# Windowed attention layers: where queries are normalised, how the mask is added, and how the softmax is exponentiated and summed

**Trace summary.** One profiled execution on the slowest core, in us unless ns is written; L12 is line 12 of the kernel. 1 busy time (PEld: TensorE's weight loads), 2 busy tenths in 40 slices (PEclk: granted clock), 3 DMA queues, 4 the chain that ended last, 5 costly groups with the idle time before them and its releaser, 6 DMA issues. The chain is left out here.

```text
span 710.7 us, 15996 instructions; the slowest of 8 cores (698.0 to 710.7 us)
## 1 busy us (share of the span) xinstructions
PE 627.1 (88%) x5727; PEld 354.0 (50%) x5727; DVE 536.4 (75%) x1118; ACT 448.0 (63%) x894; POOL 388.4 (55%) x359
## 2 busy tenths in 40 slices
PE   3727999999998987689997899999999999999985
PEld 2402233333332323256665556766666666666664
DVE  5646477787774766798886888889888888998862
ACT  4601366676664664356766767777777777777761
POOL 5500000222020032687885989789788887977840
PEclk9955599999996999999999999999999999999996
DMA  6633122324442220365233452454352464433210
GB/s 132 163 103 104 50 84 84 107 84 136 138 158 85 76 94 20 75 197 126 62 76 128 122 121 60 132 172 117 92 184 62 105 178 109 119 92 85 67 31 11
DMA packets 56614, 73.56 MB, mean 104 GB/s; under 512 B 11604, under 2 KB 37208, under 8 KB 55756
## 3 DMA queue, kind: packets, MB, share of 16 engines
q1 hardware_dynamic: 55184, 71.67, 36.7%
q10 hardware_dynamic: 840, 0.84, 0.4%
q0 software_dynamic: 512, 0.02, 0.0%
HBM read 54.80 MB, written 17.56 MB: 102 GB/s over the span
## 5 line engine op out<-in xcount | busy, mean ns | idle before, releaser
L1806 ACT ACTIVATE probs<-exp_ps 128x448 f32<-128x448 f32 x256 | 128.3, 545 | 106.1 <-PE exp_ps L1742 60.6
L1818 DVE TENSOR_REDUCE maxima<-max_ps 128x1 f32<-128x1024 f32 x112 | 134.7, 1216 | 69.1 <-PE max_ps L1710 41.0
L989 POOL TENSOR_TENSOR rn<-ss,minus_half 128x8 f32<-128x8 f32 x78 | 130.0, 1676 | 23.9 <-DVE ss L790 21.4
L996 POOL TENSOR_TENSOR t<-t 128x512 f32<-128x512 f32 x78 | 99.4, 1275 | 42.5 <-DVE t L817 41.8
L1905 POOL DMA_DIRECT2D qst<-mrow x16 | 8.6, 538 | 192.3 <-DVE mrow L1839 192.3
L1740 PE MATMUL exp_ps<-qst,kst 85*128 85x448 bf16 x256 | 83.4, 382 | 4.5 <-DMA qst<-mrow 3.6
L441 PE MATMUL proj_ps<-wqkv,xs 128*128 128x512 f32 x156 | 81.6, 606 | 2.9 <-DVE t L817 2.1
L1755 PE MATMUL acc_ps<-probs,vst 128*9 128x448 f32 x512 | 65.3, 584 | 3.8 <-ACT probs L1806 3.5
L815 DVE TENSOR_TENSOR t<-proj_ps,rot 128x512 f32<-128x512 f32 x78 | 53.5, 686 | 19.1 <-ACT sq L660 19.0
L1702 PE MATMUL max_ps<-kmx,qmx 32*128 32x512 bf16 (+1 forms) x256 | 49.1, 435 | 16.3 <-DMA band<-lines 12.2
L696 ACT ACTIVATE kT<-turn_ps 64x512 f32<-64x512 f32 x80 | 47.4, 592 | 12.5 <-PE turn_ps L458 9.6
(11 more groups left out here) (210 smaller groups left out, 1230.4 us busy)
## 6 DMA issues: line engine op xcount, KB each, us to landing
vw<-v_rows SPq DMA_DIRECT2D x38, 512.0 KB, 6.5
v_rows<-vals SPq DMA_DIRECT2D x40, 256.0 KB, 2.0
wqkv<-in_L_ffn_Wqkv SPq DMA_DIRECT2D x6, 1536.0 KB, 8.4
band<-lines SPq DMA_DIRECT2D x16, 288.0 KB
kst<-k_rows SPq DMA_DIRECT2D x16, 288.0 KB
ctx_rows<-y SPq DMA_DIRECT2D x14, 224.0 KB
wo_l<-in_L_ffn_Wo SPq DMA_DIRECT2D x6, 512.0 KB, 10.0
k_rows<-parts_k SPq DMA_DIRECT2D x8, 256.0 KB
```

What stands on the lines that cost most here:

```text
L989: pool.tensor_tensor(rn[:, c, :], ss[:, c, :], minus_half[:, 0:HC], ALU.pow)\
L996: pool.tensor_tensor(t1[:, c, :], t1[:, c, :], t2[:, c, :], ALU.add).then_inc(C["rot_summed"][c], 1)
L1806: act.activation(probs[step % PROBS][:, :], exp_ps[:, step % RING, 0:FRAME], ACT.Exp)\
L1818: dve.tensor_reduce(maxima[:, h % 2, qt, half:half + 1], max_ps[j % 2][:, :, :], AX.XY, ALU.max)\
```

**Old kernel.**

- median of 3 runs: 709.17 us (708.02 to 709.98)
- the profiled execution's own time: 712.5 us
- span of its slowest core: 710.7 us
- busy: PE, DVE, ACT, POOL: 627.1, 536.4, 448.0, 388.4 us
- in 50 us of the layers (550 to 600 us): PE, DVE, ACT, POOL: 48.74, 43.90, 36.87, 42.64 us
- scores of the second half of the heads begin, in two steps one after the other: 521.13 and 541.35 us

**Task.**

```python
def attn_layer(x, Wqkv, qs, ksc, Wo):
    qkv = x @ Wqkv
    q, k, v = jnp.split(qkv, 3, -1)
    q = l2norm(q) * qs                 # t / max(norm(t), 1e-12), by head
    k = l2norm(k) * ksc
    q = q * cos * scale + rotate_half(q) * sin * scale
    k = k * cos * inv + rotate_half(k) * sin * inv
    # local_attention: each window of 32 queries sees its own and the previous 32 keys
    mask = (it < jb) | (it > jb + w) | (jb == -1)
    sim = einsum('bhwie,bhwje->bhwij', bq, bk2) * QK_SCALE
    sim = where(mask, -finfo.max, sim)
    attn = softmax(sim, -1)
    out = einsum('bhwij,bhwje->bhwie', attn, bv2)
    return out @ Wo
for i in range(6):
    x = attn_layer(shift_tokens(x), ...) + x
    x = ffn_layer(shift_tokens(x), ...) + x
```

**Modification.**

- The queries are normalised before their transpose, on GpSimd, as the keys were; before, the factor was applied to the scores on VectorE. The factor 8 of the scores moves into the rotary tables.
- The mask is no longer put into the score bank by a matmul with the identity; VectorE adds it as it moves the scores out of PSUM.
- GpSimd no longer subtracts the maximum. The exponential takes the negated maximum as its bias, in one ScalarE instruction per head, which also gives the sum of its head. VectorE's sums fall away.
- The two products with swapped halves become one VectorE operation.
- The clamps of the squares: one for both key chunks on VectorE, and one for each query chunk on GpSimd.
- The transposed outputs are copied by VectorE and not by ScalarE.
- The lists of VectorE and GpSimd are put in another order.

```diff
@@ tensor: turn_q
-                after(pe, C["rot_summed"][c], att[n])
-                turn(("q", c, n), t1[:, c, :])
+                after(pe, normed[c], att[n])
+                turn(("q", c, n), kn[:, c, :])
@@ tensor: scores
-                pe.matmul(score_ps[j][:, :, :], ident_low[:, :], mask[:, t:t + 1, :].to_broadcast([P, HC, KEYS]),
-                          start=True, stop=False)
...
-                                       start=False, stop=(i == PC - 1))
+                                       start=True, stop=True)
@@ scalar: exp
-                half = sm[:, HC * j:HC * j + HC, :]
-                after(act, H["scores_shifted"][j], att[n])
-                act.activation(half, half, ACT.Exp).then_inc(H["exp_ready"][j], 1)
+                after(act, H["max_ready"][j], att[n])
+                after(act, H["rden_ready"][j], att[n] - 1)
+                for h in range(HC * j, HC * j + HC):
+                    last = act.activation(sm[:, h, :], sm[:, h, :], ACT.Exp, bias=mx[:, h:h + 1],
+                                          accum_out=den[:, h:h + 1])
+                last.then_inc(H["exp_ready"][j], 1)
@@ vector: squares, clamps
-                dve.tensor_scalar(ss[:, c, :], ss[:, c, :], 1e-24, QK_SCALE ** -2 if c < QC else 1.0,
-                                  ALU.max, ALU.mult).then_inc(C["ss_clamped"][c], 1)
+            def clamp_keys(n):
...
+                dve.tensor_scalar(ss[:, QC:QK, :], ss[:, QC:QK, :], 1e-24, None, ALU.max).then_inc(k_clamped, 1)
@@ vector: rotate
-                dve.tensor_tensor(o2[:, :, 0:half], v[:, :, half:DH], table(first + 1, 0, half), ALU.mult)
-                dve.tensor_tensor(o2[:, :, half:DH], v[:, :, 0:half], table(first + 1, half, DH), ALU.mult)\
-                   .then_inc(C["rot_ready"][c], 1)
+                swapped = bass.AP(bank.tensor, bank.offset + half, [bank.ap[0], [DH, HC], [-half, 2], [1, half]])
+                by_half = rot[layer % 2][:, first + 1, t:t + 1, :].rearrange("p o (s d) -> p o s d", s=2)
+                dve.tensor_tensor(o2.rearrange("p h (s d) -> p h s d", s=2), swapped,
+                                  by_half.to_broadcast([P, HC, 2, half]), ALU.mult).then_inc(C["rot_ready"][c], 1)
@@ vector: scores
-                after(dve, C["rn_ready"][j], m)
-                dve.tensor_tensor(sm[:, r, :], score_ps[j][:, :, :], rn[:, j, :].unsqueeze(2).to_broadcast([P, HC, KEYS]),
-                                  ALU.mult).then_inc(H["scores_scaled"][j], 1)
+                dve.tensor_tensor(sm[:, r, :], score_ps[j][:, :, :], mask[:, t:t + 1, :].to_broadcast([P, HC, KEYS]),
+                                  ALU.add).then_inc(H["scores_masked"][j], 1)
...
-                dve.tensor_reduce(mx[:, r], sm[:, r, :], AX.X, ALU.max).then_inc(H["max_ready"][j], 1)
+                dve.tensor_reduce(mx[:, r], sm[:, r, :], AX.X, ALU.max, negate=True).then_inc(H["max_ready"][j], 1)
...
-                dve.tensor_reduce(den[:, r], sm[:, r, :], AX.X, ALU.add).then_inc(H["den_ready"][j], 1)
-                after(dve, H["den_ready"][j], att[n])
                 dve.reciprocal(rden[:, r], den[:, r]).then_inc(H["rden_ready"][j], 1)
@@ copy_out, from scalar to vector
-                act.activation(oT[:, PC * j:PC * j + PC, :], turned(("out", j, n)), ACT.Copy)\
-                   .then_inc(H["out_copied"][j], 1)
+                dve.tensor_copy(oT[:, PC * j:PC * j + PC, :], turn_ps[i % 2][:, :].rearrange("p (a b) -> p a b", b=P))\
+                   .then_inc(H["out_copied"][j], 1)
@@ vector: order
             for n in steps:
-                denominators(n - 1, 1)
+                invert_denominators(n - 1, 1)
                 scale_out(n - 1, 1)
                 hidden(n - 2)
-                add_squares(n, 0)
+                copy_out(n - 1, 0)
+                copy_out(n - 1, 1)
                 carry_k(n)
                 add_rest(n)
                 add_ffn(n - 2)
+                add_squares(n, 1)
                 rotate(n, 1)
-                add_squares(n, 1)
                 add_attn(n - 1)
-                scale_scores(n, 0)
+                mask_scores(n, 0)
...
+                add_squares(n + 1, 0)
                 add_squares(n + 1, 2)
                 add_squares(n + 1, 3)
+                clamp_keys(n + 1)
                 normalise(n - 1)
-                denominators(n, 0)
+                invert_denominators(n, 0)
@@ gpsimd
-                after(pool, C["ss_clamped"][c], i)
                 if c < QC:
-                    after(pool, H["scores_scaled"][c], i - 1)
+                    after(pool, C["ss_ready"][c], i)
+                    pool.tensor_scalar(ss[:, c, :], ss[:, c, :], 1e-24, None, ALU.max).then_inc(q_clamped[c], 1)
+                    after(pool, q_clamped[c], i)
+                else:
+                    after(pool, k_clamped, n)
+                if c < QC:
+                    after(pool, normed[c], i - 1)
                 pool.tensor_tensor(rn[:, c, :], ss[:, c, :], minus_half[:, 0:HC], ALU.pow)\
                     .then_inc(C["rn_ready"][c], 1)
...
-            def normalise_k(n, c):
+            def normalise_heads(n, c):
...
+                pool.tensor_tensor(kn[:, c, :].rearrange("p (h d) -> p h d", d=DH),
                                    t1[:, c, :].rearrange("p (h d) -> p h d", d=DH),
                                    rn[:, c, :].unsqueeze(2).to_broadcast([P, HC, DH]), ALU.mult)\
...
-                pool.tensor_tensor(sm[:, r, :], sm[:, r, :], mx[:, r].unsqueeze(2).to_broadcast([P, HC, KEYS]),
-                                   ALU.subtract).then_inc(H["scores_shifted"][j], 1)
...
             for n in steps:
-                shift_scores(n, 0)
                 invert_rest(n)
                 add_rotated(n + 1, 2)
                 add_rotated(n + 1, 0)
                 inverse_std(n - 1)
-                shift_scores(n, 1)
                 prepare_tables(n)
+                inverse_norms(n + 1, 0)
+                normalise_heads(n + 1, 0)
                 inverse_norms(n + 1, 2)
+                normalise_heads(n + 1, 2)
                 inverse_norms(n + 1, 3)
-                normalise_k(n + 1, 2)
                 add_rotated(n + 1, 3)
-                inverse_norms(n + 1, 0)
-                normalise_k(n + 1, 3)
+                normalise_heads(n + 1, 3)
+                inverse_norms(n + 1, 1)
                 add_rotated(n + 1, 1)
-                inverse_norms(n + 1, 1)
+                normalise_heads(n + 1, 1)
```

More of the change, by code:

```diff
@@ L92, in __init__ @@
         self.base = sb("rot_base", [P, 4, FRAME_TILES, DH])
-        self.mask_in = sb("mask_in", [P, FRAME_TILES, KEYS])
-        self.mask = sb("mask", [P, FRAME_TILES, KEYS], BF16)
-        self.ident_low = sb("ident_low", [P, P], BF16)
+        self.mask = sb("mask", [P, FRAME_TILES, KEYS])
         self.edge = sb("edge", [P, 1])
@@ L124, in load_constants @@
     sp.dma_start(early.base[:, :, :, :], rot_tables).then_inc(early.consts_in, 16)
-    sp.dma_start(early.mask_in[:, :, :], masks).then_inc(early.consts_in, 16)
+    sp.dma_start(early.mask[:, :, :], masks).then_inc(early.consts_in, 16)
     sp.dma_start(early.edge[:, :], edge_flag).then_inc(early.consts_in, 16)
@@ L161, in load_feedforward_weights @@
                      allow_slow_non_contiguous=True).then_inc(done, 16)
-ATTN_DMAS, FFN_DMAS, CONST_DMAS, FILLS, TABLES = 4, 10, 3, 14, 6
+ATTN_DMAS, FFN_DMAS, CONST_DMAS, FILLS, TABLES = 4, 10, 3, 12, 6
 def loaded(layer, dmas):
@@ L184, in fill_buffers @@
     elif step == len(zeros) + 1:
-        pool.tensor_copy(early.ident_low[:, :], ident[:, :]).then_inc(filled, 1)
         pool.wait_ge(early.consts_in, CONST_DMAS * 16)
-        pool.tensor_copy(early.mask[:, :, :], early.mask_in[:, :, :]).then_inc(filled, 1)
     elif step == FILL_STEPS - 1:
@@ L215, in feedforward_stack @@
     wqkv, wo, w1, w2, b1c, lnc = early.wqkv, early.wo, early.w1, early.w2, early.b1c, early.lnc
-    rot, mask, ident_low, edge = early.rot, early.mask, early.ident_low, early.edge
+    rot, mask, edge = early.rot, early.mask, early.edge
     minus_half, mean_w, xs, kT, vw, xf, hid = (early.minus_half, early.mean_w, early.xs, early.kT, early.vw, early.xf,
@@ L266, in feedforward_stack @@
         t2 = sb("t2", [P, QK, CHUNK])
-        kn = sb("kn", [P, QC, CHUNK])
+        kn = sb("kn", [P, QK, CHUNK])
         vals = [sb(f"vals{i}", [P, VALUES, CHUNK]) for i in range(2)]
@@ L309, in feedforward_stack @@
         C = {name: [sem(f"{name}{c}") for c in range(QK)] for name in (
-            "squared", "ss_ready", "ss_clamped", "rot_ready", "rot_summed", "rn_ready", "turn_copied")}
-        k_normed = [sem(f"k_normed{c}") for c in range(QC, QK)]
+            "squared", "ss_ready", "rot_ready", "rot_summed", "rn_ready", "turn_copied")}
+        normed = [sem(f"normed{c}") for c in range(QK)]
         H = {name: [sem(f"{name}{j}") for j in range(2)] for name in (
```

(65 more changed lines are left out.)

**Effect.** The kernel now needs 10.4% more time.

The kernel went from 709.58 us to 782.19 us (781.26 to 787.11): 1.104 times the time before, 95% interval 1.0989 to 1.1092. The prediction, 752 us with a range to 782 us, had the direction and named the exponential, but was 30 us short.

The account below looks back on a forecast made before the run. TensorE, in order, waiting for ScalarE's exponential was taken to lie on the path. Per tile 3.6 - 0.8 + 0.2 = 3.0 us, about 2.3 after ScalarE's slack; over 19 tiles 43 us, so 752 us, range 720 to 782.

Parts of the forecast that it names:

- the exponential by head: In the layers, TensorE's transpose of the probabilities is held until ScalarE's exponential ends; splitting it adds 3.6 us a tile.
- The length of a half: Eight 128x64 exponentials on ScalarE at about 0.3 us each: 2.4 us a half, 1.8 us more than before.
- the running sum: Each head's sum, taken with its exponential on ScalarE, "may add something"; no size was given.
- The parts beside the exponentials: Mask matmuls -0.8 us and query path +0.2 us a tile; output copies roughly paid for, GpSimd's shifts and normalisations cancel.
- the mask matmuls: Two matmuls on TensorE taken off, 0.39 us each, 0.8 us less a tile.
- the query path: Normalisation and 1679 ns power on GpSimd now stand ahead of each query transpose; 0.2 us added a tile.
- ScalarE's slack: Idle time of ScalarE in each tile, expected to absorb some of 3.0 us, leaving about 2.3 us.
- GpSimd's exchange of two shifts for two normalisations: On GpSimd, two shifts lost and two normalisations gained, each about 1039 ns, cancel.
- The way to the other side: ScalarE's slack and lost copies absorb the longer exponentials; only mask matmuls count, 15 us, giving 694 us; chance of faster 0.10.

**Why the time rose by 72.6 us, and why the prediction fell short.**

**The main cause is the exponential by head.** TensorE takes its queue in order and can't transpose the probabilities of a half until ScalarE has ended its eight exponentials. A half went from 0.63 us to 2.75 us, twice in a step. Put alone into the kernel before, with only GpSimd's shift and VectorE's sums gone with it, it raised the 18 steps between the first and last spreading of the deviation from 369.8 to 431.4 us, 61.6 us of the 69.1 us that the whole change cost there. The idle time of TensorE's weight loads that ended with an exponential rose from 9.1 to 80.5 us there, and to 84.7 us with the whole change. The prediction had this right as the mechanism. Its sizes were off.

**The length of a half was mis-sized.** The prediction took 0.3 us a head, 2.4 us a half, from squares of other widths, and said that the running sum "may add something". Measured: 0.24 us from head to head without the sum (2.02 us a half), and 0.33 us with it (2.75 us a half), because each sum is read out by an instruction of its own. The exponentials grew by 4.24 us a step (2 x 2.12) and not by 3.6 us. The groups by line and shape in the kernel after, 480 to 780 us (busy us, mean ns | idle before):

```profile
L699 ACT ACTIVATE sm<-sm,mx 128x64 f32<-128x64 f32 x192 | 63.8, 335 | 0.1
...
L699 ACT ACTIVATION_READ_ACCUMULATOR sm<-sm,mx 128x1 f32 x192 | 36.1, 188 | 0.0
```

The Trainium skill, page "ScalarE: Activation LUTs", section "What ACT_TABLE_LOAD costs", puts an ACTIVATE whose bias is a per-partition pointer at 280 ns plus 0.833 ns per column, and has neighbours overlap by about 93 ns. By that rule 64 columns are 333 ns and 240 ns from start to start; the traces agree, with 335 ns and 0.24 us. The sum's readout, 188 ns long and 0.09 us on top of each head, is shown by these traces.

**The parts beside the exponentials were sized with the wrong sign, and this is the step that failed most.** The prediction summed 3.6 us a step for the exponentials, less 0.78 us for the mask matmuls, plus 0.2 us for the query path, and took off 0.7 us for ScalarE's slack, which left 2.3 us and 43 us in all. Measured: 3.84 us a step. The exponentials alone cost 3.42 us a step (61.6 us / 18), against 2.9 us after the deduction: 0.5 us short. All other parts, put at -0.58 us, added 0.42 us (7.5 us / 18) instead: 1.0 us short. Counted in the other order it is the same: with the softmax of before put back and its shift on VectorE the rest of the change cost 31.9 us, 1.8 us a step, against -0.58, and the exponentials added 37.2 us on top, 2.1 us a step against 2.9.

**Something was absorbed, but not by ScalarE's slack.** The stretch holds the exponentials of 35 halves of the heads. With them alone changed they became 74 us longer in all and the time rose by 61.6 us. ScalarE's idle time lies where it waits for TensorE, early in the step and after the second half; in the steps of the kernel after that were read, it has none between the table load and the copies behind the first half's exponentials. What shrank were other waits of TensorE. Its weight loads' wait for the scaled attention output, from 300 to 790 us (total us, times, longest us), before and with the exponentials alone:

```profile
PEld turn_ps L458 <- DVE ob L869: 13.7, 20, 2.3
```

```profile
PEld turn_ps L458 <- DVE ob L870: 0.5, 2, 0.2
```

That kernel also lost GpSimd's shift and VectorE's sums, and what these gave back was not parted. So the 0.7 us deduction came near the 0.8 us a step that did not show (4.24 - 3.42), for a reason that the traces do not bear out; that is luck. Nor is the absorbed share fixed. In the kernel after without the shift, going from the whole exponential to one by head without the running sum made the exponentials 49 us longer and cost 14.0 us (395.0 to 409.0 us). Adding the running sum, which also takes VectorE's sums away, made them another 26 us longer and cost 29.9 us (409.0 to 438.9 us).

**TensorE itself became slower, which the prediction put at nothing.** The 18 steps of one core, before, with the exponentials alone, and after (stretch, its length, busy us and instructions of TensorE's matmuls, its weight loads, VectorE, ScalarE and GpSimd, then TensorE's granted clock, DMA share, GB/s):

```profile
329.60:699.30 369.70, 343.95 (x3798) 241.91 (x3796) 310.18 (x699) 269.68 (x536) 297.73 (x257) 1.00 0.39 105
```

```profile
322.00:753.90 431.90, 357.08 (x3798) 253.76 (x3797) 283.36 (x662) 339.11 (x1061) 263.36 (x222) 0.96 0.33 90
```

```profile
335.20:774.90 439.70, 351.27 (x3764) 250.43 (x3762) 281.35 (x579) 320.07 (x1025) 305.21 (x289) 0.96 0.33 88
```

With the exponentials alone, the same 3798 matmuls took 13.1 us longer, at a granted clock of 0.96 against 1.00 (1.00 is the upper of its two levels, 2.4 GHz). After the change 34 mask matmuls, 13.1 us, are gone, and the other 3764 took 20.4 us longer. So some 13 of the 61.6 us, and some 20 of the 69.1 us, are matmuls that took longer and not waits. The clock fell where waits were added and was back at 1.00 with whole exponentials and the short multiplication in place of the power; how much of the longer matmuls is the clock and how much their start after a wait was not parted.

**The query path was taken as almost free.** The prediction gave 0.2 us a step to the normalisation and the 1.65 us power now ahead of each query transpose. On top of the exponentials, the other parts together add 7.5 us over the 18 steps (431.4 to 438.9 us), although the 34 mask matmuls of the stretch, 13 us, are gone; the others therefore cost some 21 us, if the mask's whole length is counted, and some 7 us of that are the longer matmuls (20.4 less 13.1 us). With whole exponentials the path comes into the open: after the change, with the softmax of before and its shift on VectorE, the 18 steps took 401.7 us, 31.9 us above before, and 380.8 us with a 0.2 us multiplication in place of the queries' 1.65 us power, which is 1.2 us a step. The costs do not add: 61.6 us alone and 31.9 us for the rest are 93.5 us, and the change cost 69.1 us. While TensorE waits for the exponential, GpSimd gets on with the queries, so the two waits cover each other in part: TensorE's weight loads waited 6.3 to 12.7 us, by core, for normalised heads after the change, and 29.3 to 35.4 us with the exponentials whole and the shift on VectorE. What the rest is made of (11.0 us with the short power, before the mask matmuls' gain is counted) was not parted further.

**GpSimd's exchange of two shifts for two normalisations** was called neutral, and for its load it nearly is (297.7 us busy in the stretch before, 305.2 us after). Put back beside the normalisations, GpSimd's shift cost 15.7 us over the 18 steps (395.0 to 410.7 us), against 6.7 us on VectorE (395.0 to 401.7 us). What it costs in the kernel before, where the queries did not wait for GpSimd, no run shows.

**The way to the other side,** 694 us, needed the exponentials to be absorbed and the mask matmuls to count alone. Even with the exponentials whole and the shift left out, the stretch stayed 25.2 us above before.

**What to carry to other kernels.**

An engine that is busy 64% of the time can still set the pace of another one that takes its queue in order: compare the length of the instruction that the other waits for, not the busy shares. A longer wait first takes the place of the waiting engine's other waits, so its price is not proportional: 49 us more of exponentials cost 14.0 us, the next 26 us cost 29.9 us. And price the small parts in the same way: an instruction that moves ahead of one that the in-order engine needs is not free because it fits in an idle engine. Splitting a ScalarE operation by head to get its bias and sum for free pays the fixed part of an instruction each time, here eight times 0.24 us and 0.09 us more for each sum, against 0.63 us for the whole; the Trainium skill, page "Perfetto Trace Analysis", section "Optimizing Scalar/DVE Operations", says that grouping into larger operations helps a saturated engine, and here it mattered on one that was not saturated. Two waits in one loop hide each other, so undoing the larger one need not give back what it cost alone (61.6 us alone, 37.2 us back when it was undone with the shift on VectorE).

**What the runs showed that was not expected.**

The one operation for the swapped halves gained less than its shown length. It is shown with 679 ns against two of 415 ns, 0.15 us less, but what counts is from start to start. Before, and then after (timelines of one step; the last row is the next operation in VectorE's list):

```profile
521.31 0.58 ACT L660 ACTIVATE sq<-proj_ps 128x512 f32<-128x512 f32 x1
...
521.93 0.69 DVE L815 TENSOR_TENSOR t<-proj_ps,rot 128x512 f32<-128x512 f32 x1
...
523.20 0.68 DVE L841 TENSOR_TENSOR sm<-score_ps,rn 128x512 f32<-128x512 f32 x1
```

```profile
561.30 0.58 ACT L654 ACTIVATE sq<-proj_ps 128x512 f32<-128x512 f32 x1
...
561.91 0.69 DVE L804 TENSOR_TENSOR t<-proj_ps,rot 128x512 f32<-128x512 f32 x1
...
563.12 0.68 DVE L831 TENSOR_TENSOR sm<-score_ps,mask 128x512 f32<-128x512 f32 x1
```

A rotation takes 1.27 us with three operations and 1.21 us with two (1.26 and 1.15 us where the scaling of the output follows): neighbouring operations of VectorE overlap at their ends, and the sum of their shown lengths counts that twice. The rotation ahead of this one lasts 1.31 us to the next start in both kernels, which looks as if nothing were gained; there the next one starts only when ScalarE's square has ended (521.89 and 561.88 us).

TensorE's granted clock falls inside the step, behind the waits. In the step of the kernel after from which the rows above are taken, TensorE was busy for 1.44 us from 563 to 566 us and for 0.90 us from 568 to 571 us, around the exponentials of the two halves, and for nearly all of the time between and behind them. From 571 to 574 us its granted clock was 0.50, the lower of its levels, 1.2 GHz; the first of these three:

```profile
571.00:572.00 1.00, 1.00 (x5) 1.00 (x6) 0.18 (x1) 0.00 (x0) 1.00 (x2) 0.50 0.00 0
```

The four transposes that followed the second wait took 1.11 us, where those after the first wait took 0.66 us, and the six matmuls behind them 1.49 us, against 0.88 us in the kernel before:

```profile
571.91 1.49 PE L567 MATMUL small_a<-xn,w 128*114 128x128 f32 x6
```

```profile
527.80 0.88 PE L573 MATMUL small_a<-xn,w 128*114 128x128 f32 x6
```
